# A selective scan cut into pieces of four states, with decays and scanned states in PSUM

### What does this kernel compute?

```python
dt, Bm, Cm = split(u @ Wx.T)               # 32, 16 and 16 columns, each RMS-normalised
delta = softplus(dt @ Wdt.T + dt_bias)
def step(state, xs):
    d_t, B_t, C_t, u_t = xs
    dA = exp(d_t[..., None] * A)
    state = dA * state + (d_t * u_t)[..., None] * B_t[:, None, :]
    y_t = einsum('bdn,bn->bd', state, C_t)
    return state, y_t
y = (y + u * D_param) * silu(gate)
```

### What does the change do?

Decays and scanned states move to PSUM, in pieces of four states (1,024 elements): two buffers of decays, one of h. The product with C is written to a new SBUF tile `hc` with two buffers. The scan therefore reads decays from PSUM and x from SBUF and writes PSUM; the multiplication reads h from PSUM and C from SBUF. The zeros at the sequence starts are written once, and the activations skip them. B and C arrive in four pieces each. ScalarE loads one table set ahead, and Abs, Exp and Ln go pair by pair. VectorE makes the first two pieces of x itself; GpSimd waits for them and for all of delta * u.

```diff
-        dA = sb("sc_dA", [P, 2, MN, TOK])
-        h = sb("sc_h", [P, 2, MN, TOK])
+        hc = sb("sc_hc", [P, 2, MN, TOK])
+        dA = [ps(f"sc_dA{i}", [P, PW]) for i in range(2)]
+        h = ps("sc_h", [P, PW])
...
         def _(act):
+            act.preload_act_table_set("natural_log_exp_and_others")
...
-            act.activation(ax[:], ax[:], ACT.Exp, scale=-1.0).then_inc(e_done, 1)
-            act.wait_ge(e_done, 1)
-            for m in range(MC // 2):
-                act.activation(ax[:, 2 * m:2 * m + 2, :], ax[:, 2 * m:2 * m + 2, :], ACT.Ln, bias=1.0).then_inc(l_done, 1)
+                act.wait_ge(ax_done, m + 1)
+                act.activation(ax[:, two, :], ax[:, two, :], ACT.Exp, scale=-1.0).then_inc(e_done, 1)
+                act.wait_ge(e_done, m + 1)
+                act.activation(ax[:, two, :], ax[:, two, :], ACT.Ln, bias=1.0).then_inc(l_done, 1)
...
-                for n in range(MN):
-                    last = act.activation(dA[:, k % 2, n, :], delta[:, k, :], ACT.Exp, scale=A[:, k, n:n + 1])
-                last.then_inc(dA_done, 1)
+                src = delta[:, k, :].rearrange("p (b t) -> p b t", t=Q)[:, :, 1:]
+                for q in range(PIECES):
+                    at = PIECES * k + q
+                    if at >= 2:
+                        act.wait_ge(h_done, at - 1)
+                    for n in range(PN):
+                        dst = dA[at % 2][:, n * TOK:(n + 1) * TOK].rearrange("p (b t) -> p b t", t=Q)[:, :, 1:]
+                        last = act.activation(dst, src, ACT.Exp, scale=A[:, k, q * PN + n:q * PN + n + 1])
+                    last.then_inc(dA_done, 1)
...
-            pool.wait_ge(b_in, 16)
+            pool.wait_ge(x0_done, EARLY)
+            pool.wait_ge(du_done, MC // 2)
             for k in range(MC):
-                pool.wait_ge(du_done, k // 2 + 1)
+                for q in range(0 if k else EARLY, PIECES):
+                    if k == 0 or k == 1 and q < EARLY:
+                        pool.wait_ge(b_in[q], 16)
+                    if k >= 2:
+                        pool.wait_ge(h_done, PIECES * (k - 2) + q + 1)
+                    pool.tensor_tensor(x[:, k % 2, piece(q), :], du[:, k, :].unsqueeze(1).to_broadcast([P, PN, TOK]),
+                                       b_all[:, piece(q), :], ALU.mult).then_inc(x_done, 1)
...
+            biased(0)
+            biased(1)
+            steps(0)
+            biased(2)
+            dve.wait_ge(du_done, 1)
+            early(0)
+            biased(3)
+            dve.wait_ge(xb_done, MC)
+            for i in range(2):
+                dve.memset(dA[i][:].rearrange("p (r t) -> p r t", t=Q)[:, :, 0:1], 0.0).then_inc(reset, 1)
+            steps(1)
+            early(1)
+            steps(2)
+            steps(3)
...
-                dve.tensor_tensor_scan(h[:, b].rearrange("p n t -> p (n t)"), dA[:, b].rearrange("p n t -> p (n t)"),
-                                       x[:, b].rearrange("p n t -> p (n t)"), 0.0, ALU.mult,
-                                       ALU.add).then_inc(h_done, 1)
-                dve.wait_ge(h_done, k + 1)
-                for half in (slice(0, HALF), slice(HALF, MN)):
-                    dve.tensor_tensor(h[:, b, half], h[:, b, half], c_all[:, half, :], ALU.mult).then_inc(hc_done, 1)
-                if k:
-                    finish(k - 1)
+                    if at:
+                        dve.wait_ge(hc_done, at)
+                    dve.tensor_tensor_scan(h[:], dA[at % 2][:], x[:, k % 2, piece(q)].rearrange("p n t -> p (n t)"), 0.0,
+                                           ALU.mult, ALU.add).then_inc(h_done, 1)
...
+                    dve.wait_ge(h_done, at + 1)
+                    dve.tensor_tensor(hc[:, k % 2, piece(q)], h[:].rearrange("p (n t) -> p n t", n=PN),
+                                      c_all[:, piece(q), :], ALU.mult).then_inc(hc_done, 1)
+                    if k and q == 1:
+                        finish(k - 1)
```

More of the change, by code:

```diff
@@ L1527, in stage_scan @@
     W = 2 * TOK
+    PN = 4
+    PIECES = MN // PN
+    PW = PN * TOK
+    EARLY = 2
     with ExitStack() as st:
@@ L1541, in stage_scan @@
         ax = sb("mp_ax", [P, MC, TOK])
-        dA = sb("sc_dA", [P, 2, MN, TOK])
         x = sb("sc_x", [P, 2, MN, TOK])
-        h = sb("sc_h", [P, 2, MN, TOK])
+        hc = sb("sc_hc", [P, 2, MN, TOK])
         y1 = sb("sc_y1", [P, 2, TOK])
         y2 = sb("sc_y2", [P, 2, TOK])
-        par = ps("mp_par", [P, TT * MSP])
-        turn = ps("mp_turn", [MR, 2 * TOK])
-        dl = [ps(f"mp_dl{m}", [P, W]) for m in range(MC // 2)]
+        dA = [ps(f"sc_dA{i}", [P, PW]) for i in range(2)]
+        h = ps("sc_h", [P, PW])
         yp = [ps(f"sc_yp{i}", [P, TOK]) for i in range(2)]
+        par = h[:, 0:TT * MSP]
+        turn = h[0:MR, COLS:COLS + 2 * TOK]
+        dl = [dA[m // 2][:, m % 2 * W:(m % 2 + 1) * W] for m in range(MC // 2)]
         (par_ready, sq_done, ss_done, s2_done, s3_done, ms_done, rr_done, n1_done, n2_done, turn_ready, dtT_done,
-         bcT_done, bc_out, b_in, c_in, dl_ready, xb_done, ax_done, e_done, l_done, d_done, du_done) = (
+         bcT_done, bc_out, dl_ready, xb_done, ax_done, e_done, l_done, d_done, du_done) = (
              sem(f"mp_{x}") for x in (
                  "par_ready", "sq_done", "ss_done", "s2_done", "s3_done", "ms_done", "rr_done", "n1_done",
-                 "n2_done", "turn_ready", "dtT_done", "bcT_done", "bc_out", "b_in", "c_in", "dl_ready", "xb_done",
+                 "n2_done", "turn_ready", "dtT_done", "bcT_done", "bc_out", "dl_ready", "xb_done",
                  "ax_done", "e_done", "l_done", "d_done", "du_done"))
+        b_in = [sem(f"mp_b_in{q}") for q in range(PIECES)]
+        c_in = [sem(f"mp_c_in{q}") for q in range(PIECES)]
         dA_done, reset, x_done, x0_done, h_done, hc_done, y_ready, y1_done, y2_done, hi_done, lo_done = (
@@ L1559, in stage_scan, with piece @@
                                      "y1_done", "y2_done", "hi_done", "lo_done"))
-        HALF = MN // 2
         block = st.enter_context(nc.Block())
+        def piece(q):
+            return slice(q * PN, (q + 1) * PN)
         @block.sync
@@ L1567, in _ @@
             sp.wait_ge(bc_out, 16)
-            sp.dma_start(b_all[:], bc_dram[0:MN].unsqueeze(0).to_broadcast([P, MN, TOK])).then_inc(b_in, 16)
-            sp.dma_start(c_all[:], bc_dram[MN:].unsqueeze(0).to_broadcast([P, MN, TOK])).then_inc(c_in, 16)
+            for q in range(PIECES):
+                sp.dma_start(b_all[:, piece(q)],
+                             bc_dram[q * PN:(q + 1) * PN].unsqueeze(0).to_broadcast([P, PN, TOK])).then_inc(b_in[q], 16)
+                sp.dma_start(c_all[:, piece(q)],
+                             bc_dram[MN + q * PN:MN + (q + 1) * PN].unsqueeze(0).to_broadcast(
+                                 [P, PN, TOK])).then_inc(c_in[q], 16)
         @block.tensor
@@ L1593, in _ @@
                 for n in range(MN):
-                    if n % HALF == 0:
-                        pe.wait_ge(hc_done, 2 * k + n // HALF + 1)
-                    last = pe.matmul(yp[k % 2][:], c.ident[:], h[:, k % 2, n, :], start=n == 0, stop=n == MN - 1)
+                    if n % PN == 0:
+                        pe.wait_ge(hc_done, PIECES * k + n // PN + 1)
+                    last = pe.matmul(yp[k % 2][:], c.ident[:], hc[:, k % 2, n, :], start=n == 0, stop=n == MN - 1)
                 last.then_inc(y_ready, 1)
@@ L1600, in _ @@
         def _(act):
+            act.preload_act_table_set("natural_log_exp_and_others")
             act.wait_ge(par_ready, 1)
-            act.activation(sq[:].rearrange("p t n -> p (t n)"), par[:], ACT.Square).then_inc(sq_done, 1)
+            act.activation(sq[:].rearrange("p t n -> p (t n)"), par, ACT.Square).then_inc(sq_done, 1)
             act.wait_ge(turn_ready, 1)
+            act.activation(bcT[:], turn[:, TOK:], ACT.Copy).then_inc(bcT_done, 1)
             act.activation(dtT[:], turn[:, 0:TOK], ACT.Copy).then_inc(dtT_done, 1)
-            act.activation(bcT[:], turn[:, TOK:], ACT.Copy).then_inc(bcT_done, 1)
             for m in range(MC // 2):
+                two = slice(2 * m, 2 * m + 2)
                 act.wait_ge(xb_done, 2 * m + 2)
-                act.activation(ax[:, 2 * m:2 * m + 2, :], delta[:, 2 * m:2 * m + 2, :], ACT.Abs).then_inc(ax_done, 1)
-            act.wait_ge(ax_done, MC // 2)
-            act.activation(ax[:], ax[:], ACT.Exp, scale=-1.0).then_inc(e_done, 1)
-            act.wait_ge(e_done, 1)
-            for m in range(MC // 2):
-                act.activation(ax[:, 2 * m:2 * m + 2, :], ax[:, 2 * m:2 * m + 2, :], ACT.Ln, bias=1.0).then_inc(l_done, 1)
+                act.activation(ax[:, two, :], delta[:, two, :], ACT.Abs).then_inc(ax_done, 1)
+                act.wait_ge(ax_done, m + 1)
+                act.activation(ax[:, two, :], ax[:, two, :], ACT.Exp, scale=-1.0).then_inc(e_done, 1)
+                act.wait_ge(e_done, m + 1)
```

(75 more changed lines are left out.)

### What does the profiler show before the change?

How to read it: one execution, slowest core, us unless ns; L and a number is a source line. 1 busy time by engine, 2 the same in 40 slices (tenths; PEclk the granted TensorE clock), 3 DMA queues, 4 the chain that set the end, 5 groups by cost and what they waited for, 6 DMA issues and landing times. The chain is left out here.

```text
span 1883.4 us, 23845 instructions
## 1 busy us (share of the span) xinstructions
PE 1614.0 (86%) x8390; PEld 1337.5 (71%) x8390; DVE 1033.1 (55%) x1683; ACT 760.6 (40%) x1524; POOL 688.1 (37%) x596
## 2 busy tenths in 40 slices
PE   7799999999998876888999999999999885255549
PEld 5578888888886656767788888888887674234438
DVE  5525555555556554464244444444445565999853
ACT  5434444444444423363343333343333444322163
POOL 4523443444443000153243433333333112488512
PEclk9999999999999987999999999999999986666869
DMA  7400110111020714182101011011020552000030
GB/s 266 141 29 18 40 40 12 45 39 39 11 78 12 226 64 179 50 290 90 62 17 40 12 51 40 11 45 45 11 84 11 169 167 90 0 0 1 0 82 12
DMA packets 74741, 123.29 MB, mean 65 GB/s; under 512 B 6709, under 2 KB 42709, under 8 KB 70570
## 3 DMA queue, kind: packets, MB, share of 16 engines
q1 hardware_dynamic: 74666, 122.31, 19.7%
HBM read 102.86 MB, written 19.43 MB: 65 GB/s over the span
## 5 line engine op out<-in xcount | busy, mean ns | idle before, releaser
L67 PE MATMUL x_c_kp<-x_w_hi,x_ct_hi 128*128 128x512 f32 x512 | 210.7, 411 | 11.9 <-POOL x_ct_lo L756 8.5
L67 PE MATMUL x_c_vp<-x_w_hi,x_ct_hi 128*128 128x512 f32 x512 | 211.8, 414 | 2.0 <-ACT x_c_vv L613 2.0
L762 POOL TENSOR_TENSOR x_c_krr<-x_c_kms,minus_half 128x4 f32<-128x4 f32 x128 | 128.9, 1007 | 229.9 <-DVE x_c_kms L671 229.9
L69 PE MATMUL x_c_kp<-x_w_hi,x_ct_lo 128*128 128x512 f32 x512 | 201.5, 394 | 0.0
L69 PE MATMUL x_c_vp<-x_w_hi,x_ct_lo 128*128 128x512 f32 x512 | 200.8, 392 | 0.0
L68 PE MATMUL x_c_kp<-x_w_lo,x_ct_hi 128*128 128x512 f32 x512 | 200.6, 392 | 0.0
L68 PE MATMUL x_c_vp<-x_w_lo,x_ct_hi 128*128 128x512 f32 x512 | 199.9, 390 | 0.0
L613 ACT ACTIVATE x_c_vv<-x_c_vp 128x512 f32<-128x512 f32 x128 | 76.5, 597 | 300.7 <-PE x_c_vp L69 300.7
L756 POOL TENSOR_TENSOR x_ct_lo<-x_ct_raw,x_ct_hi 128x512 fp32r<-128x512 f32 x62 | 79.5, 1282 | 306.8 <-ACT x_ct_hi L599 306.8
L1596 PE MATMUL sc_yp<-sc_h,ident 128*128 128x256 f32 x256 | 88.4, 522 | 112.3 <-DVE sc_h L1719 112.3
L1596 PEld LDWEIGHTS sc_yp<-sc_h,ident 128*128 128x128 f32 x256 | 68.6, 275 | 132.4 <-DVE sc_h L1719 77.2
(11 more groups left out here) (332 smaller groups left out, 3792.5 us busy)
## 6 DMA issues: line engine op xcount, KB each, us to landing
x_ct_raw<-ctxT SPq DMA_DIRECT2D x64, 256.0 KB, 3.2
x_o_raw<-wo SPq DMA_DIRECT2D x64, 256.0 KB, 6.1
x_q_raw<-wq SPq DMA_DIRECT2D x14, 1024.0 KB, 5.8
x_q_raw<-wkv SPq DMA_DIRECT2D x8, 1024.0 KB, 5.4
q_scratch<-x_ocur SPq DMA_DIRECT2D x32, 256.0 KB, 2.3
x_c_qcur<-q_scratch SPq DMA_DIRECT2D x16, 512.0 KB, 4.0
o_scratch<-x_ocur SPq DMA_DIRECT2D x16, 512.0 KB, 3.0
x_o_oraw<-o_scratch SPq DMA_DIRECT2D x32, 256.0 KB, 3.6
```

Source lines behind the costliest of these rows:

```text
L67: pe.matmul(out, a_hi, b_hi, start=first, stop=False)
L69: return pe.matmul(out, a_lo, b_hi, start=False, stop=last)
L762: pool.tensor_tensor(krr[:, j, :], kms[:, j, :], c.minus_half[:, 0:GRP], ALU.pow).then_inc(krr_done, 1)
```

### How long did it take before?

| | |
|---|---|
| median of 3 runs | 1892.3 us (1885.99 to 1894.87) |
| profiled execution | span 1883.4 us |
| busy: PE, DVE, ACT, POOL | 86%, 55%, 40%, 37% of the span |
| DVE L1698 and L1703, which close a block | 0.471 and 0.425 us each time |
| ACT table loads in the stage (L1611, L1614, L1625) | three of 1.28 us |
| ACT decays, L1625, x128 | 51.8 us |
| B and C replicated to all partitions, 2,048 KB each | landed 7.2 and 11.7 us after their issue |

### What happened to the run time?

The kernel now needs 3.8% less time.

The changed kernel takes 1821.0 us (median of 4 runs, 1817.0 to 1824.3) against 1893.3 us before: ratio 0.9623, 95% interval 0.9599 to 0.9647, 72 us less. The forecast was 1825 us, between 1811 and 1843.

A forecast was written before the change was run, and what follows sets the result against it. The prediction took VectorE's scans and multiplications by C to bound the stage; savings of 45 us (loop), 19 us (opening) and some 3 us (tail), together 67 us, gave 1825 us, 8 times in 10 between 1811 and 1843.

The forecast's parts named there:

- the multiplications by C wait for GpSimd: In the old loop, two multiplications by C take 11.3 us a block, against 4.83 us without GpSimd's product beside them.
- a scan with one input in PSUM is free of GpSimd too: In the changed loop, scans no longer wait for GpSimd and cost some 2.25 us per piece of 1,024 elements.
- The rival: In the loop, scan and multiplication still exclude GpSimd: 203 us with the closings, kernel about 1907 us; no separate chance given.
- The loop: Scans and multiplications by C over eight blocks of channels: 121 us instead of 166.5, so 45 us fall away.
- the closing pairs: Pairs of VectorE operations that close the blocks, adding 7 us to the loop's 114 us.
- the waits between VectorE's operations: Idle time between VectorE's scans and multiplications in the changed loop, put at under 0.1 us.
- The opening: The stretch before the first scan: two stalls, three table loads and the half-width product leave the path, 19 us less.
- The tail: Sum over states after the last multiplication: shrinks from eight to four states, some 3 us less.
- the three terms: Savings forecast for loop (45 us), opening (19 us) and tail (some 3 us), together 67 us, all on the path.

### Why was the prediction right, and where its terms were off?

The main cause of the 72 us: VectorE no longer waits for GpSimd. Both engines read SBUF, and a VectorE operation with two SBUF inputs and a GpSimd operation exclude each other: the second waits until the first has ended (two multiplications by C took 13.14 us beside a GpSimd product, and 4.83 us without one). With the decays and the scanned states in SBUF and everything else of the change kept, the kernel took 1885.4 us; with both in PSUM it takes 1821.0. So by the medians 64 us hang on where these two tiles lie (the kernel before, measured along with each, took 1893.3 and 1891.3 us, 2 us apart), and the pieces and the new opening alone bring 6 us against 1891.3. By the traces, whose spans lie 62.1 us apart, the loop itself is 59.2 us longer with both in SBUF (183.0 against 123.8), so a few of the 64 us lie in code that both kernels share.

- That the multiplications by C wait for GpSimd was read from two rows, 5.65 us on average for one half-block against 4.83 us for two in the last block, where GpSimd had no product left. This held: with PSUM under them they take 1.22 us for a quarter, 39.2 us in all instead of 89.7.
- That a scan with one input in PSUM is free of GpSimd too was inferred from a different operation, a multiplication in an attention stage. It held: with the decays alone put back in SBUF the scans took 3.00 us instead of 2.30 and the kernel 1846.6 us; with the scanned states alone put back, the scans stayed at 2.29 us, the multiplications took 1.94 us and the kernel 1843.1.
- The rival, that one SBUF input is enough to exclude GpSimd (1907 us; its loop, put at 203 us, adds up to 204), did not come true: ten GpSimd products ran without a pause in 23.11 us beside scans and multiplications at their own lengths.
- The loop was forecast at 121 us and lasted 123.8. The 121 held the closing pairs of all eight blocks, of which the last, 0.9 us, falls behind the loop as it is measured, so the miss is 3.7 us. The term that was off is the waits between VectorE's operations, put at under 0.1 us a piece: VectorE was busy for 118.2 of the 123.8 us, which is 5.6 us idle, or 0.17 us a piece. A scan also took 2.30 us; the sum had 2.25, and a quarter of the old scan of 8.69 us is 2.17.
- The opening was forecast to shrink by 19 us, and shrank by 20.1 from the end of the stage's first matmuls. The first scan came at 1598.4 and not at the forecast 1594.5, since the stage began 1.5 us later and its first matmuls took 7.06 us instead of 3.76: the granted clock over them was 0.50, TensorE's lower level of 1.2 GHz, against 1.00 (2.4 GHz) before. TensorE had stood idle for 3.34 us ahead of them, before the change for 0.94 us. With GpSimd let in as early as before, the first scan came 8.3 us later, counted from those matmuls, and the kernel took 1829.0 us; how the other 11.8 us of the 20.1 divide among the table loads, softplus by pairs and the smaller first products is open.
- The tail was put at 3 us and gave 4.6. Less is left to sum after the last multiplication: 1.99 us of matmuls, at the full granted clock (1.00, 2.4 GHz), against 6.6 us before.

By the trace the three terms are 67.4 us, where 67 was forecast: the loop gave 2.3 us less than its 45, the opening 1.1 and the tail 1.6 us more. That the sum is so close is partly luck, as these errors cancelled; the mechanism is not.

### What carries over to other kernels?

When a VectorE row is several times longer at one place than at another with the same shape, look for a GpSimd row at the same time and count the SBUF inputs of both. Moving one input of each VectorE operation to PSUM lets the two engines run side by side, but every operation of the loop needs it: half the move left 22 to 26 us of 64. Holding GpSimd back until VectorE's operations ahead of the loop were done saved 8.3 us here, because the loop had room for the products held back. With the tiles in SBUF and the rest of the change kept it had none: the opening shrank by 20 us and the loop grew by 16.5.

### What did the runs show that was not expected?

- Finer pieces do not soften the exclusion. With pieces of four states but all in SBUF, the loop took 183.0 us, against 166.5 for whole blocks in SBUF: scan, product, multiplication and product follow one another in turn. By their length most of the 16.5 us are GpSimd's first products, which before the change ran ahead of the first scan (14.06 us from 1594.47) and in that run fall into the loop; no run separates this.
- The profile counts the wait as work: with all in SBUF a scan of 1,024 elements shows 4.22 us while GpSimd makes products, and a GpSimd product 3.82 us on average, against 2.30 and 2.35 us when nothing is in the way. A VectorE that looks busy is not at its limit: in the kernel before it was busy for 165.3 of the loop's 166.5 us.
- One operation of the changed loop still has two SBUF inputs, the multiplication by the gate. It took 0.92 us once, beside GpSimd, instead of 0.42: in all 0.5 us.
